# A ViT layer on one core: the first attention with four heads to 64 partitions, and its softmax sums taken by the value product

### What is the reference?

```python
q = shape_heads(x @ Wq + bq); k = shape_heads(x @ Wk + bk); v = shape_heads(x @ Wv + bv)
pos_k = (rel_table @ Wpk + bpk)[ids].reshape(Sx, Sx, H, D)
pos_q = (rel_table @ Wpq + bpq)[ids].reshape(Sx, Sx, H, D)
scores = jnp.einsum('bhid,bhjd->bhij', q, k)
scores = scores + jnp.einsum('bhid,ijhd->bhij', q, pos_k)
scores = scores + jnp.einsum('ijhd,bhjd->bhij', pos_q, k)
attn = jax.nn.softmax(scores / math.sqrt(D * 3.0), axis=-1)
out = jnp.einsum('bhij,bhjd->bhid', attn, v)
out = out.transpose(0, 2, 1, 3).reshape(Bx, Sx, EMB) @ Wo + bo
```

### What does the change do?

Features are held on 128 partitions: half 0 is features 0 to 127 (heads 0 to 7), half 1 is features 128 to 191 twice (heads 8 to 11), by doubled weight columns. Scores take four heads in one product of 64 rows and 144 columns, against keys that are zero but in one head (`keA`, made by VectorE; `keB`, made by GpSimd). The probabilities are turned by products with a permutation; the blend has the turned probabilities as stationary operand and values plus three columns of ones as moving one, so that tokens are rows and the softmax sums stand beside the output; reciprocal and scaling follow, and two products with a selection (`o_turn`) bring features back to rows. The clock product in `turn` is gone.

```diff
+        keA = aqk[:, 0:4 * TOK].rearrange("p (e t b) -> p e t b", e=4, t=T)
+        keB = aqk[:, 4 * TOK:6 * TOK].rearrange("p (e t n) -> p e t n", e=4, t=T)
+        cA = ax[:, 0:T * GC].rearrange("p (i c) -> p i c", i=T)
+        cB = ax[:, T * GC:T * GC + T // 2 * GC].rearrange("p (i c) -> p i c", i=T // 2)
...
+        kn = ax[:, v0:v0 + 2 * TOK].rearrange("p (m t b) -> p m t b", m=2, t=T)
         vn = ax[:, v0:v0 + NT * D].rearrange("p (n o) -> p n o", o=D)
...
+        VG = (0, 2, 6, 10, 14, 18)
...
-            for i in range(0, T, 4):
-                sp.wait_ge(c_ready, i // 2 + 2)
+            for g in range(GRID):
+                i = GRID * g
+                sp.wait_ge(c_ready, 3 * g + 2)
                 for m in range(2):
-                    sp.dma_start(cd[:, i:i + 4, m * HALF_C:(m + 1) * HALF_C],
-                                 ax[64 * m:64 * m + 64, i * HALF_C:(i + 4) * HALF_C].rearrange("p (i c) -> p i c", i=4)
-                                 ).then_inc(c_out, 16)
+                    sp.dma_start(cd[:, i:i + GRID, m * GC:(m + 1) * GC], cA[64 * m:64 * m + 64, i:i + GRID, :]).then_inc(c_out, 16)
...
-            def qk_unit(u):
+            def qk_group(units):
+                for u in units:
...
+                    for h in range(2):
+                        t0 = i * CHUNK + h * HC
+                        pe.matmul(bank[:, 2 * (u % 3) + h, 0:HC], wqk[:, which, h, m * P:(m + 1) * P],
+                                  ht[:, h, t0:t0 + HC], start=True, stop=False)
+                for u in units:
+                    i, which, m = u // 4, u % 4 // 2, u % 2
+                    for h in range(2):
+                        t0, r0 = i * CHUNK + h * HC, 64 - 64 * h
+                        mm = pe.matmul(bank[:, 2 * (u % 3) + h, 0:HC], wqk[r0:r0 + 64, which, 1 - h, m * P:(m + 1) * P],
+                                       ht[r0:r0 + 64, 1 - h, t0:t0 + HC], start=False, stop=True)
+                    mm.then_inc(qk_ps, 1)
...
+            def low(src, side, t, b, c0):
+                for g in range(2):
+                    mm = pe.matmul(bank[64 * g:64 * g + 64, b, c0:c0 + GC].rearrange("p (h w) -> p h w", w=T),
+                                   src[64 * g:64 * g + 64, 0, t, :], bdt[64 * g:64 * g + 64, side, 0, :, T - 1 - t:2 * T - 1 - t],
+                                   start=True, stop=True)
...
             def scores(n):
...
+                for g, ib in ((0, 0), (1, 1), (1, 0), (0, 1), (2, 0), (2, 1)):
+                    r0 = 64 * (g if g < 2 else ib)
+                    keys = keA[r0:r0 + 64, :, :, 2 * n + ib] if g < 2 else keB[r0:r0 + 64, :, :, n]
+                    mm = pe.matmul(bank[64 * ib:64 * ib + T, GQ * (n % 2) + g, 0:GC].rearrange("p (e j) -> p e j", e=4),
+                                   qn[r0:r0 + 64, g // 2, :, 2 * n + ib], keys, start=True, stop=True)
...
             def turn(n):
...
-                keep_clock(1, 6)
-                pe.wait_ge(s_nrm, n + 1)
+                pe.wait_ge(s_exp, n + 1)
                 for k in range(4):
-                    mm = pe.transpose(bank[0:H3 * T, 6, k * P:(k + 1) * P],
-                                      sring[:, n % NR, k * H3 * T:(k + 1) * H3 * T], ident)
+                    mm = pe.matmul(bank[0:H3 * T, 6, k * 2 * T:(k + 1) * 2 * T],
+                                   sring[0:100, n % NR, k * H3 * T:(k + 1) * H3 * T], perm[0:100, :], start=True, stop=True)
...
             def blend(n):
...
                 if n:
+                    pe.wait_ge(s_nrm, n)
+                for k in range(4):
+                    for ib in range(2):
+                        mm = pe.matmul(bank[64 * ib:64 * ib + T, 7, k * VC:(k + 1) * VC],
+                                       ptr[0:H3 * T, n % 2, k, T * ib:T * ib + T],
+                                       vbd[0:H3 * T, n // 2 % 2, 2 * (n % 2) + ib, k, :], start=True, stop=True)
...
+            def o_turn(n):
+                pe.wait_ge(s_nrm, n + 1)
+                pe.wait_ge(pt_sb, min(n + 2, PAIRS))
...
+                for m in range(2):
+                    mm = pe.matmul(bank[0:HALF, 6, (8 + 2 * m) * T:(10 + 2 * m) * T], osb[0:100, n % 2, m * HALF:(m + 1) * HALF],
+                                   keep[0:100, :], start=True, stop=True)
...
-            for n in range(PAIRS + 4):
+            for n in range(PAIRS + 5):
                 if n < PAIRS:
                     scores(n)
...
+                if 0 <= n - 4 < PAIRS:
+                    blend(n - 4)
+                if n >= 5:
+                    o_turn(n - 5)
                 if 0 <= n - 3 < PAIRS:
                     turn(n - 3)
-                if n >= 4:
-                    blend(n - 4)
...
             def values_out(n):
                 dve.wait_ge(v_ps, n + 1)
+                if n == 0:
+                    dve.wait_ge(k_ready, 4 * GRID)
+                    dve.wait_ge(kb_ready, 8 * GRID)
...
-            def total(n):
-                dve.wait_ge(s_exp, n + 1)
-                dve.tensor_reduce(rs[0:100, n % NR, :], v3(sring[0:100, n % NR, :]), AX.X, ALU.add).then_inc(s_tot, 1)
-                dve.wait_ge(s_tot, n + 1)
-                dve.reciprocal(rs[0:100, n % NR, :], rs[0:100, n % NR, :]).then_inc(s_inv, 1)
...
+            def normalised(n):
+                dve.wait_ge(o_ps, n + 1)
...
+                step(dve.reciprocal(inv, o[:, :, GW:VC]))
+                settle()
+                dve.tensor_tensor(osb[0:100, n % 2, :].rearrange("p (k r d) -> p k r d", k=4, r=H3),
+                                  o[:, :, 0:GW].rearrange("p k (r d) -> p k r d", r=H3),
+                                  inv.unsqueeze(3).to_broadcast([100, 4, H3, DH]), ALU.mult).then_inc(s_nrm, 1)
...
             for n in range(NT):
                 pool.wait_ge(htr_ps, n + 1)
                 pool.tensor_tensor(nat[:, n, :], nat[:, n, :], brow_bc("bo1"), ALU.add).then_inc(hb_ready, 1)
-            for n in range(PAIRS + 1):
...
-                    pool.tensor_tensor(sv, sv, rs[0:100, k % NR, :].unsqueeze(2).to_broadcast([100, H, T]),
-                                       ALU.mult).then_inc(s_nrm, 1)
+            pool.wait_ge(hb_ready, NT)
+            for i in range(GRID):
+                pool.wait_ge(kt_ready, 2 * i + 2)
+                for e in range(4):
+                    for ib in range(2):
+                        r0 = 64 * ib
+                        if i or e or ib:
+                            pool.wait_ge(kb_ready, 8 * i + 2 * e + ib)
+                        pool.tensor_scalar(keB[r0:r0 + 64, e, GRID * i:GRID * i + GRID, :],
+                                           kn[r0:r0 + 64, 1, GRID * i:GRID * i + GRID, ib:B:2],
+                                           hm4[r0:r0 + 64, e:e + 1], None, ALU.mult).then_inc(kb_ready, 1)
+            for n in range(PAIRS):
...
```

More of the change, by code:

```diff
@@ L39 @@
 GW = H3 * DH
-OROWS = 64 + GW
+G4 = 4 * DH
+GC = 4 * T
 HT_COLS = H * T
@@ L78, in build @@
         hmask = cs[0:HALF, 2 * P:2 * P + 6]
-        emask = cs[0:HALF, 2 * P + 6:2 * P + 8]
+        c0 = 2 * P + 11 + T
+        hm4 = cs[:, c0:c0 + 4]
+        ones3 = cs[:, c0 + 4:c0 + 4 + H3]
+        perm = cs[:, c0 + 4 + H3:c0 + 4 + H3 + 2 * T]
+        keep = cs[:, c0 + 4 + H3 + 2 * T:c0 + 4 + H3 + 4 * T]
         sidem = cs[:, 2 * P + 8:2 * P + 10]
@@ L140, in build @@
-        vbd = arg[:, 1200:1200 + 8 * D].rearrange("p (s n o) -> p s n o", s=2, n=4)
-        ot = aht[0:OROWS, :].rearrange("p (m t b) -> p m t b", m=2, t=T)
+        VC = GW + H3
+        ptr = arg[:, 0:8 * 2 * T].rearrange("p (s k c) -> p s k c", s=2, k=4)
+        o0 = 8 * 2 * T
+        vbd = arg[:, o0:o0 + 32 * VC].rearrange("p (s n k c) -> p s n k c", s=2, n=4, k=4)
+        vbf = arg[:, o0:o0 + 32 * VC].rearrange("p (n c) -> p n c", c=VC)
+        o0 += 32 * VC
+        zeroed = o0
+        wos = arg[0:HALF, o0:o0 + 2 * D].rearrange("p (m o) -> p m o", m=2)
@@ L369, in build, with vbank @@
         QE_ACT = [(1, k) for k in range(6)]
+        VG = (0, 2, 6, 10, 14, 18)
+        def vbank(n):
+            g = [v0 <= n < v1 for v0, v1 in zip(VG, VG[1:])].index(True)
+            return (2, 3, 4, 5)[n - VG[g]] if g and g % 2 == 0 else (6, 7, 0, 1)[n - VG[g]]
         XCH = [(2, 3), (0, 1), (1, 2), (3, 5), (5, 7), (7, 9), (9, 12)]
@@ L577, in h_turn @@
                     pe.wait_ge(ht_ready, n - 1)
[L578 to L581, removed]
+                pe.transpose(bank[:, 6 + n % 2, 0:P], nat[:, n, 0:P], ident)
+                pe.transpose(bank[:, 6 + n % 2, P:2 * P], nat[:, n, D - P:D], ident).then_inc(htr_ps, 1)
             def rel_product():
@@ L594, in rel_product @@
                 mm.then_inc(pk_ps, 1)
-            def qk_unit(u):
[L598 to L609, removed]
+            def qk_group(units):
+                for u in units:
+                    i, which, m = u // 4, u % 4 // 2, u % 2
+                    pe.wait_ge(ht_ready, TPR * (i + 1))
+                    if u >= 3:
+                        o = u - 3
+                        if o % 4 < 2:
```

(137 more changed lines are left out.)

210 lines of the change are left out of this document (93 added, 117 removed).

### What does the profiler show before the change?

The page is one execution under the profiler, slowest core; times in us unless marked ns, Lnnn a source line. Parts: engine busy times, 40 slices in busy tenths (PEclk is TensorE's granted clock), DMA queues, the critical chain, the costliest instruction groups (busy, mean ns, idle before and its releaser), DMA issues.

```text
span 476.5 us, 9899 instructions
## 1 busy us (share of the span) xinstructions
PE 438.9 (92%) x4030; PEld 368.0 (77%) x4030; DVE 330.0 (69%) x777; ACT 179.1 (38%) x330; POOL 169.6 (36%) x192
## 2 busy tenths in 40 slices
PE   3999899999999999999999977999799999999990
PEld 1679799999655777877777766866689888999990
DVE  3996876965262777589999847647589784676441
ACT  2812312200344410057777722458443163323310
POOL 0023133032590000179889823203031255343610
PEclk9999999999999999999999999999989999999996
DMA  8980110000040038733444371457000040000002
GB/s 333 425 366 1 52 27 0 2 0 2 1 150 0 1 87 257 207 55 79 83 77 90 47 240 45 130 159 136 2 3 1 24 123 1 0 27 27 24 28 48
DMA packets 55943, 40.03 MB, mean 84 GB/s; under 512 B 30506, under 2 KB 53562, under 8 KB 55386
## 3 DMA queue, kind: packets, MB, share of 16 engines
q1 hardware_dynamic: 52586, 34.57, 25.6%
q10 hardware_dynamic: 3056, 4.33, 2.7%
q0 software_dynamic: 256, 0.49, 0.4%
HBM read 26.31 MB, written 13.07 MB: 83 GB/s over the span
## 4 chain that ended last, share of the span: by engine, by line
PE 71%; DVE 14%; ACT 4%; issue 4%; DMA 2%; POOL 2%; POOLq 0%; SPq 0%; DVEq 0%; ACTq 0%
PE bank L520 13%; PE bank L926 7%; PE bank L607 7%; PE bank L676 6%; PE bank L639 6%; PE bank L910 5%; PE bank L506 3%; PE bank L915 3%; PE bank L699 2%; PE bank L629 2%; PE bank L687 2%; PE bank L784 2%; PE bank L727 2%; PE bank L858 2%; DMA arena_ht<-in_wtok 1%
## 5 line engine op out<-in xcount | busy, mean ns | idle before, releaser
L520 PE MATMUL bank<-arena_qk,arena_x 128*128 128x193 f32 x528 | 91.5, 332 | 2.2 <-DVE arena_x L992 1.5
L520 PEld LDWEIGHTS bank<-arena_qk,arena_x 128*128 128x128 f32 x528 | 88.2, 193 | 4.2 <-issue 3.8
L1650 POOL TENSOR_TENSOR arena_nn<-arena_nn,st 100x432 f32<-100x432 f32 x32 | 34.6, 1080 | 65.9 <-DVE st L1165 65.6
L926 PE MATMUL bank<-arena_qk,arena_x 128*128 128x192 f32 x216 | 38.6, 330 | 0.0
L1526 ACT ACTIVATE arena_nn<-arena_nn 100x432 f32<-100x432 f32 x32 | 18.7, 584 | 52.4 <-POOL arena_nn L1650 52.4
L926 PEld LDWEIGHTS bank<-arena_qk,arena_x 128*128 128x128 f32 x216 | 34.9, 189 | 2.2 <-issue 2.2
L676 PE MATMUL bank<-arena_qk 32*36 32x72 f32 x768 | 34.0, 403 | 0.8 <-DVE arena_x L1118 0.8
L1656 POOL TENSOR_TENSOR arena_nn<-arena_nn,rs 100x432 f32<-100x432 f32 x32 | 32.7, 1021 | 1.3 <-DVE rs L1149 1.0
L1605 ACT ACTIVATE arena_x<-bank,bf1s 128x384 f32<-128x384 f32 x36 | 18.3, 579 | 37.6 <-PE bank L915 37.6
L1625 POOL TENSOR_TENSOR arena_qk<-arena_nn 128x512 f32<-128x512 f32 x6 | 8.0, 1336 | 68.2 <-DVE arena_nn L1000 68.2
L607 PE MATMUL bank<-arena_ht,arena_x 96*96 96x384 f32 x96 | 31.3, 486 | 0.0
(11 more groups left out here) (204 smaller groups left out, 905.0 us busy)
## 6 DMA issues: line engine op xcount, KB each, us to landing
arena_x<-in_x SPq DMA_DIRECT2D x3, 1536.0 KB, 19.5
c_scratch<-arena_x SPq DMA_DIRECT2D x18, 216.0 KB, 3.8
arena_nn<-c_scratch SPq DMA_DIRECT2D x32, 121.5 KB
arena_x<-in_x ACTq DMA_DIRECT2D x3, 768.0 KB, 7.6
arena_ht<-in_wtok SPq DMA_DIRECT2D x4, 576.0 KB, 11.0
arena_x<-in_x SPq DMA_DIRECT2D x1, 2304.0 KB, 29.1
chosen_scratch<-arena_nn SPq DMA_DIRECT2D x2, 864.0 KB, 5.4
v_scratch<-arena_x ACTq DMA_DIRECT2D x6, 288.0 KB, 3.4
```

Source lines behind the costliest of these rows:

```text
L520: mm = pe.matmul(bank[:, b, c0:c0 + D + 1], xs[:, slot(r), c, u, :], vw[:, a, u, c, :], start=(first and c == 0), stop=(last and c == CH - 1))
L926: mm = pe.matmul(bank[:, 6 + n % 2, 0:D], hid[:, i % 3, k, j * P:(j + 1) * P], w2s[:, k, :], start=(k == 0), stop=(k == FF // P - 1))
L1650: pool.tensor_tensor(sv, sv, mx[0:100, n % NR, :].unsqueeze(2).to_broadcast([100, H, T]), ALU.subtract).then_inc(s_sub, 1)
```

### How fast was the old version?

| | us |
|---|---|
| median of 3 runs | 479.42 (478.66 to 481.02) |
| the profiled execution: its own time | 478.34 |
| its span | 476.5 |
| busy: TensorE / VectorE / ScalarE / GpSimd | 438.9 / 330.0 / 179.1 / 169.6 |
| queries and keys on TensorE (L607) | 123.7 to 156.3 |
| first and second position scores (L639) | 156.2 to 169.6 and 171.9 to 185.3 |
| the other value tiles end; the first scores of the loop start | 196.5; 197.23 |
| loop: from one pair's first score to the next one's (230.15, 232.50, 234.82) | 2.33 |
| loop, per pair on TensorE: scores, clock product, turn, blend (L676, L506, L687, L699) | 1.0, 0.3, 0.5, 0.5 |
| last blend ends, output product starts (L727) | 278.5; 278.98 |

### What was expected?

The prediction took TensorE to bound queries and keys and the loop, with GpSimd's masks delaying the stages between. Its sum was 479.4 - 1.5 - 7.7 + 1.3 = 471.5 us, range 461 to 479 us.

### What happened to the run time?

The edit cost 9.1% of the run time.

The change made the kernel slower: 526.2 us median (522.8 to 527.65, 4 runs) against 480.22 us (478.66 to 483.9), ratio 1.091, 95% interval 1.085 to 1.097. The forecast was 471.5 us.

The account below looks back on a forecast made before the run.

Parts of the forecast that it names:

- 2.09 was forecast: Loop over pairs: period of 2.09 us with TensorE full, from 2.33, winning 32 x 0.24 = 7.7 us.
- its sum for TensorE in the loop: Loop, per pair: scores 0.73, turning 0.49, values 0.55 and back-turn 0.24 make 2.0 us, without the clock product.
- 0.49: Loop on TensorE: turning the probabilities takes 0.49 us per pair.
- 12 passes of 144 columns, paired, 0.73 us: Loop on TensorE: scores per pair fall from 1.0 to 0.73 us, with passes running two at a time.
- about 2.0: Loop on VectorE: a 0.36 us product replaces the 0.84 us sum; about 2.0 us per pair with its reciprocal.
- near 1.8: Loop on ScalarE: its work stays near 1.8 us per pair.
- The chain: Before the loop: GpSimd adds output bias until 143 us, then masks until 172; VectorE's first value tile and position sums wait.
- the road to the slower side that the prediction named: Masks at 0.85 us end near 184, loop 11 us later and winning only 5: about 484 us; chance of slower 0.12.
- Stores of the position scores: Before the loop: stores start near 175 us instead of 174.31; 576-byte pieces instead of 864 make them no quicker.
- The overlap that the prediction made a condition: Queries and keys: if two 64-row products on different rows overlap, the 31 us stage gives back about 7 us.
- 1.3 us given back: Drain of the loop: it becomes longer and costs 1.3 us of what the loop wins.

### Why was the prediction wrong?

The main cause: the loop over pairs is bound by TensorE and its period became longer, 3.01 us instead of 2.33, where 2.09 was forecast. The loop with its drain makes 24.0 of the 44.5 us by which the span grew; masks on GpSimd make 11.6, and what follows the loop, mostly through a clock that fell, 8.9. Of the 55 us between forecast and result, the period is 32 x 0.92 = 29 us. The step of the prediction that failed is its sum for TensorE in the loop, "2.0" us a pair: scores, turning and back-turn were priced at 0.73, 0.49 and 0.24 us and took 1.27, 0.85 and 0.40. The largest miss is that of the scores, which read their keys with wide spacing. Against the kernel before, the turning and the back-turn lost more: 0.72 us a pair, for 0.27 in the scores.

**Scores, the step that failed most.** "12 passes of 144 columns, paired, 0.73 us" took the rate of the position products (0.43 ns a column), whose moving operand lies together. The keys of one image lie 256 bytes apart (128 for the high heads), so that no two columns lie together. The total was 12 x 144 = 1,728 columns in 1.27 us; before, 24 x 72 = 1,728 columns, just as widely spaced, in 1.0 us. So the row of the old scores, 0.58 ns a column spread over six small tiles of the array, was nearer than that of the position products; it too would have given 1.0 and not 1.27. What the four tiles lose against six was not tested. With adjacent columns of the stored keys read instead (so of other keys) and nothing else changed, the scores took 0.66 us and the kernel 506 to 508 us instead of 526. As the kernel before had the same spacing, it explains the miss of the forecast better than the loss: against before, the scores lost 0.27 us a pair. The Trainium skill, in "SBUF — State Buffer", section "Door 1: The DMA port swizzle (why `[64,N]` ≈ `[32,N]`)", in its note on cachelines, says that a stride is free only as far as consecutive accesses share a line of 16 bytes, four float32 values. By that rule, keys 128 or 256 bytes apart pay on each column, and the measurement agrees in direction: 1.27 against 0.66 us.

**Turning.** "0.49" counted 72 streamed columns in each of eight passes (61 ns each). It took 0.85 us. Each pass needs a new stationary operand of 108 columns, and the passes start 95 ns apart; when they streamed 36 columns, the turning still took 0.82 us, so the streamed columns do not set the pace. The four transposes of before were one pass each, 0.53 us together. The back-turn missed in the same way: 0.40 us for 0.24 forecast, its passes 85 ns apart with a stationary operand of 96 columns and the same 72 streamed. That the load sets the pace fits these figures; no run varied the width alone. The Trainium skill, in "TensorE: Matmul & The Clock Gate", section "LDWEIGHTS (loading the stationary operand)", gives the load as columns divided by 1.2, in ns, whatever the rows. An estimate from this figure is 90 ns for 108 columns and 80 for 96. The trace has 95 and 85 ns from pass to pass.

So the account of a pair against the kernel before is: +0.27 for scores, +0.32 for the turning, +0.40 for the back-turn, -0.32 for the clock product: +0.67 us. From the first pair's scores to the last pair's the loop took 19.0 us more. The value product kept its 0.49 us (0.55 forecast).

**VectorE and ScalarE in the loop** were sized too high: the new product of 192 columns took its 0.36 us, but the means of their instructions add up to 1.79 us a pair for VectorE ("about 2.0") and 1.37 for ScalarE ("near 1.8"). It made no difference, as they were no limit: VectorE stood idle 38 us in the loop waiting for scores. The work taken from it and from GpSimd bought no time there.

**Masks of the high keys.** The chain was right: output bias until 143.1 us, then the 48 masks, then VectorE and everything behind. The size was not: 0.89 us each, of which 0.79 busy, where 0.6 had been estimated from an operation on 192 elements in 128 partitions. Half the partitions made them no quicker. They ended at 185.7 us, not 172. This was the road to the slower side that the prediction named, at 0.85 us, 184 us and a loop 11 us later; it came 11.6 us later. With three masks in four left out, the loop started 14.1 us earlier and the kernel took 511.1 us.

**Stores of the position scores** were as forecast: 18.85 us from the first store to the first load, for 19.01 before, in pieces of 576 bytes for 864. The position products nearly kept theirs: 13.9 us for the first side, where it was 13.4, and 13.4 for the second in the kernel whose masks did not hold it up.

**Queries and keys** gave back about 3 us, not 7 (1.16 us a unit instead of 1.30). The overlap that the prediction made a condition came true: once a group runs, two 64-row passes start together every 162 ns (151.691, 151.854, 152.016, 152.179 in the kernel after), 81 ns each, and a full pass takes 162. What was left out is the change from one shape to the other, twice for every three units: from the last full pass to the first 64-row pair 0.26 us and from there to the second pair 0.27, from the last pair to the full passes 0.45 and from there to the second of them 0.24, each instead of 0.16. By the steady rate three units would take 12 x 162 + 12 x 81 ns = 2.92 us; they took 3.48, and 8 x 0.56 = 4.5 us is what is missing from the 7. What holds TensorE at these changes was not tested.

**The drain and behind it.** The "1.3 us given back" in the drain were 5.1: from the last scores to the output product took 14.3 us instead of 9.2. What follows the loop had no term at all, and took 206.4 us instead of 197.5. Behind the last scores TensorE waits 0.5 us before each value product; before the change it multiplied an identity in such places, and the clock was at 1.00. Without it the mean granted clock was 0.61 from 311 to 324 us, and 0.51 from 376 to 386, where TensorE had first waited 2.76 us for gathered rows of the second attention, instead of 1.20. With three such products put into each of the waits of the drain, and nothing else, the clock did not fall in either place, that later wait was 1.27 us, the part behind the loop took 198.9 us, and the kernel 516.7. So the clock products give this time back, but only 1.9 us of the 7.5 lie where the drain's fall was; 5.6 lie behind the shorter wait, and how the two hang together stays open.

Masks mostly left out, clock products in the drain and adjacent key columns together gave 486.7 us, 0.8% above the kernel before (interval 0.3 to 1.2%). This is no usable version, since it leaves out keys and reads others. Nor does it show that these three causes make up the 46 us: adjacent keys give back 0.61 us a pair, of which the change had lost only 0.27, and this surplus of 11 us hides most of the 13 us that the turning and the back-turn still cost.

### What carries over to other kernels?

Price a matmul by what it reads as well as by its columns: a rate taken from products with adjacent moving columns did not hold here for columns far apart (0.66 against 1.27 us for the same products), and halving a narrow stream of 72 columns behind a stationary operand of 108 saved next to nothing (0.85 to 0.82 us). Count the changes between shapes too: they ate over half of what two overlapping 64-row products had won. Before counting work taken from other engines as a gain, ask whether the loop waits for them; here one engine was full, and the change gave it three longer steps for one dummy product saved. A product that only keeps the clock earned its place in the drain; the loop of 3.01 us, in which TensorE never waited, kept the clock at 1.00 without it. For a shorter loop, with waits in it, this is not shown. And when an edit is tried to undo a cost, compare what it gives back with what the change had cost: here one gave back more than twice as much.

### What did the runs show of the hardware that was not expected?

- Spacing of the moving operand: twelve passes of 144 float32 columns took 1.27 us with 128 or 256 bytes from column to column and 0.66 us with adjacent ones. The eight passes of the low heads took 0.65 us at 256 bytes and 0.32 adjacent, the four of the high heads 0.62 us at 128 bytes and 0.35 adjacent (up to the start of what follows): half the spacing was no cheaper.
- Two 64-row passes of 192 columns on different rows overlapped fully, a pair every 162 ns, but each change between 128-row and 64-row products cost 0.1 to 0.3 us more than that.
- GpSimd took 0.79 us for 64 partitions x 192 elements with one input, read at every second element, and 0.67 us for 128 x 192 with two: half the partitions saved nothing. VectorE took 0.35 us for 128 x 192 with two, one of them in PSUM. The Trainium skill, in "GPSIMD Engine Reference", its opening, calls the engine the wrong choice for ordinary elementwise arithmetic, with the vector engine about twice as fast; this trace agrees, at 1.9 times for the operation on 128 x 192 (0.67 to 0.35).
- The granted clock fell to half (0.50 from 180 to 187 us) while TensorE stood still for 11.93 us, and the first position products after it took 3.15 us where the next took 1.63. The wait thus cost more than its own length. Waits of only 0.5 us in the drain, repeated between short groups of products, were followed by a fall as well.
- Once down, the clock did not come back by TensorE being busy. In the one traced execution of the kernel with all three edits, TensorE waited 1.57 us for VectorE at 206.3 us, the clock fell to 0.50 at about 209, and it stayed there for 140 us, with TensorE busy throughout the loop. The scores took 1.13 us a pair there instead of 0.66:

```profile
220.00:240.00 20.00, 20.00 (x192) 16.75 (x192) 8.39 (x20) 4.28 (x13) 4.55 (x5) 0.50 0.21 39
```
